# A graph network's sheaf layer: the place of TensorE's adding columns among the vector columns, and the number of one-hot rows VectorE makes on entering a half block

## The chip, the cores and the metric

One core of a Trainium2 chip runs the whole kernel in one launch. The metric is the device time of a run in microseconds (us); the time before is the median of three runs, 8892.39 us (8891.98 to 8900.06).

## What is computed

The reference is four graph layers over 6250 nodes with 16 features and 206250 edges, each layer behind a layer norm and with a residual: a graph convolution, an edge-conditioned convolution, a sheaf layer and an edge-attention layer. Only the sheaf layer is touched. Cut to what matters, it computes for every edge:

```python
h_sd = relu(concat([x[src], x[dst]]) @ W1.T + b1) @ W2.T + b2     # and h_ds with src and dst swapped
F = I - 2 v v^T / |v|^2          # one reflection from h_sd, one from h_ds
L_sd = -F_s^T F_d                # 16 x 16, never formed: two dot products with each vector do
msg_s, msg_d = coef * L_sd @ x[dst], coef * L_sd^T @ x[src]
out = relu(x - sum of msg_s by src - sum of msg_d by dst)
```

## The kernel before, in words

**Tiling.** The edges lie sorted by destination, 1612 for each of the 128 partitions. The sheaf layer walks them in 62 blocks (`NB`) of 26 columns (`J`), a column being 128 edges, and each block in two halves of 13 columns (`JH`). Blocks 0 and 1 are written out, then a loop runs whose turn holds two blocks, and the last blocks are written out again (on VectorE the last 10, on TensorE the last 2). Every engine has its own instruction stream, in order, and waits on semaphores; no planner reorders anything.

**What one half block needs, in order.**
1. GpSimd (POOL) gathers the source rows of 13 columns by 13 indirect DMAs (`sources`, L1990). For the first 55 blocks (`NBL`) it also issues 4 indirect DMAs in each block for the next layer (`lines`, L1999) and adds two small index tensors (`ids_of`, L2007). Only two `got` buffers exist: `sources` waits on `s_msg` until the messages of the same half two blocks ago are made (the semaphore is raised at L2390).
2. VectorE transposes the gathered rows (`turned`, L2293), once the gathers have landed and TensorE has read the tile before.
3. TensorE makes the hidden layer (`hidden`, L2031), ScalarE applies ReLU (L2141), and TensorE makes two vectors for each edge, column by column (`vectors`, bias at L2041, columns at L2043).
4. ScalarE copies the vectors and squares them (L2117, L2118).
5. VectorE makes the messages from them in 12 levels (`messages`, L2307 to L2321) and spreads them to wide rows in 5 more (`widened`, L2345 to L2356). Level 4 is followed by `turned` for the next half: this closes a circle from one half to the next.
6. TensorE adds the wide rows into two PSUM banks by a one-hot row over high node digits, column by column, 6 matmuls for each column (`add`, L2079). Of 13 one-hot rows a half, ScalarE makes 4 (columns 2, 5, 8, 11) and VectorE 9 (`choose`, L2282), which go through a ring of 4 tiles (`NR`). `choose` therefore waits until TensorE has added the column four VectorE rows earlier. These additions lag one block behind the vectors.

**TensorE's order.** One `phase` handles vectors of one half and additions (`sums`) of another: columns 0 to 3 are added, then `hidden`, then columns 4 to 7, then the 13 vector columns with additions of columns 8 to 12 among them; what is left follows. So columns 0 to 3 of one phase stand directly behind the vectors of the phase before.

**VectorE's order.** `half_step` makes one row (`choose`), waits for the copied vectors, and goes through the 17 levels; behind level 4 stands `turned`, behind every even level one more row. Between the half steps stand `sums` (a scan, L2271 and L2272) or `hold` (a scan, L2263), and at the head of a block `fixed` (L2240), which patches the gathered lines.

Of the kernel before, what the change touches and what calls it, by code (L numbers as in the profile page):

```python
# [104 lines left out]
def gnn_kernel(nc, a, out):  # L105
# [29 lines left out]
    with ctx:  # L135
# [132 lines left out]
        def walk(e, n, step, ch=None, per=0, head=0, tail=2):  # L268

            for k in range(head):  # L270
                step(At(k))
            with e.Fori(0, (n - head - tail) // 2) as i:
                if ch:
                    ch.loop(i, 2 * per)
                step(At(head, i))
                step(At(head + 1, i))
            if ch:
                ch.end((n - head - tail) // 2)
            for k in range(n - tail, n):
                step(At(k))  # L280
# [383 lines left out]
        def turn_wait(e, s, value):  # L664


            e.wait_ge(s, value)
            e.sem_inc(s_turns, 1)
# [1191 lines left out]
        NR = 4  # L1860
# [8 lines left out]
        with c:  # L1869
# [59 lines left out]
            with nc.Block() as block:  # L1929
# [90 lines left out]
                @block.tensor  # L2020
                def _(e):
                    e.wait_ge(s_w, 16 * (21 + NPIECE))
                    e.sem_inc(s_acc, NR)

                    def hidden(at, half):

                        turn_wait(e, s_gT, at.of(2, half + 1))
                        turn_wait(e, s_zc, at.of(4, 2 * half + 4))
                        for t in range(4):
                            rows = slice(t * 2 * D, (t + 1) * 2 * D)  # L2030
                            e.matmul(pz[:, t * 512:t * 512 + JH * 2 * D], Wz[rows, :],  # L2031
                                     gT[half].rearrange("p j f -> p (j f)")[rows, :], start=True, stop=True).then_inc(s_z[t], 1)

                    def vectors(at, half, col):

                        if col == 0:
                            turn_wait(e, s_zc, at.of(4, 2 * half + 6))

                            turn_wait(e, s_vcopy, at.of(2, half + 1))
                            turn_wait(e, s_vc, at.of(2, half + 1))  # L2040
                            e.matmul(pv[half][:, 0:JH * 2 * D], ones_b[:, :], b2_rows[:, :], start=True, stop=False,  # L2041
                                     skip_group_check=True)
                        mm = e.matmul(pv[half][:, col * 2 * D:(col + 1) * 2 * D], zT[:, col, :, :].rearrange("p t f -> p (t f)"), W2[:, :],  # L2043
                                      start=False, stop=False, skip_group_check=True)
                        if col == JH - 1:
                            mm.then_inc(s_used, 1)

                    def phase(at, half, sums=()):

                        sums = list(sums)  # L2050
                        for q in sums[:4]:
                            add(*q)
                        hidden(at, half)
                        for q in sums[4:8]:
                            add(*q)
                        rest = sums[8:]
                        for col in range(JH):
                            vectors(at, half, col)
                            if col % 2 and rest:
                                add(*rest.pop(0))  # L2060
                        for q in rest:
                            add(*q)

                    def add(at, j):

                        half, col = divmod(j, JH)
                        if col == 0:
                            turn_wait(e, s_wide, at.of(2, half + 1))
                        if col in BY_ACT:
                            if col == BY_ACT[0]:  # L2070
                                turn_wait(e, s_act, at.of(2, half + 1))
                            hot = hot_act[half][:, BY_ACT.index(col), :]
                        else:
                            n = BY_DVE.index(j)
                            turn_wait(e, s_hot, at.of(JD, n + 1))
                            hot = hot_hi[(at.b * JD + n) % NR]
                        for part in range(NPIECE):
                            for k in range(2):
                                mm = e.matmul(pacc[k][:, 0:HH], wide[at.b][half][:, part, col, :],  # L2079
                                              hot[:, k * HH:(k + 1) * HH],  # L2080
                                              start=False, stop=False, skip_group_check=True)
                        mm.then_inc(s_acc, 1)

                    def step(at):
                        first, second = ([(at, half * JH + j) for j in range(JH)] for half in range(2))
                        if at.k < NB - 1:
                            phase(at.plus(1), 1, first)
                        else:
                            second = first + second
                        if at.k < NB - 2:  # L2090
                            phase(at.plus(2), 0, second)
                        else:
                            for q in second:
                                add(*q)

                    phase(At(0), 0)
                    phase(At(0), 1)
                    phase(At(1), 0)
                    walk(e, NB, step, head=2)
# [105 lines left out]
                def _(e):  # L2205
# [19 lines left out]
                    for c0 in range(0, L, NHI):  # L2225
                        cols = slice(c0, min(c0 + NHI, L))
# [48 lines left out]
                    def choose(at, j):  # L2275

                        n = BY_DVE.index(j)
                        if n >= NR:
                            e.wait_ge(s_acc, at.of(J, BY_DVE[n - NR] + 1 + NR))
                        elif at.k > 0:  # L2280
                            e.wait_ge(s_acc, at.of(J, BY_DVE[n - NR] + 1 + NR - J))
                        e.tensor_scalar(hot_hi[(at.b * JD + n) % NR][:, :], number[:, :], src_hi[:, bass.ds(at.of(J, j), 1)], None,  # L2282
                                        ALU.is_equal).then_inc(s_hot, 1)
# [79 lines left out]
                    def half_step(at, half, chosen=True):  # L2363

                        nxt = at.plus(1)
                        cols = [j for j in BY_DVE if j // JH == half] if chosen else []
                        if at.k < NB - 1:
                            if cols:
                                choose(at, cols.pop(0))
                            e.wait_ge(s_vcopy, nxt.of(2, half + 3))  # L2370
                            e.wait_ge(s_vc, nxt.of(2, half + 3))
                            then = nxt.plus(half)
                            levels = messages(nxt, half)
                            n_msg = len(levels)
                            if nxt.k < NB - 2:
                                levels[0].append(lambda: e.tensor_copy(idx[nxt.b][:, half * JH:(half + 1) * JH],
                                                                       srci[:, bass.ds(nxt.plus(2).of(J, half * JH), JH)]))
                            for k, level in enumerate(levels + widened(nxt, half)):
                                if k == n_msg + 4 and nxt.k >= 2:
                                    e.wait_ge(s_acc, at.of(J, (half + 1) * JH - J + NR))  # L2380
                                for make in level:
                                    n = ch.do(make())
                                if k == 4 and then.k < NB:
                                    turned(then, 1 - half)
                                if cols and k % 2 == 0:
                                    choose(at, cols.pop(0))
                                ch.wait(n)
                                if k == n_msg - 1:
                                    e.sem_inc(s_vfree, 1)
                                    e.sem_inc(s_msg, 1)  # L2390
                                if k == n_msg:
                                    e.sem_inc(s_lo, 1)
                            e.sem_inc(s_wide, 1)
                        for j in cols:
                            choose(at, j)
# [14 lines left out]
                    for half in range(2):  # L2410
                        half_step(At(-1), half, chosen=False)
# [637 lines left out]
```

## Time and profile before

| what | value |
|---|---|
| median of three runs | 8892.39 us |
| the profiled execution, its own time | 8899.45 us |
| its span, first to last instruction | 8897.7 us |
| TensorE busy over the span | 7169.3 us, 81% |
| VectorE busy | 7498.9 us, 84% |
| ScalarE busy | 4806.8 us, 54% |
| GpSimd busy | 6403.7 us, 72% |
| mean granted TensorE clock | 0.897 of full speed |
| sheaf walk, first to last addition | 3113.7 to 5649.4 us |

The times of the table are from the profile page. Busy shares are averages over four layers with different limits, so the sheaf stretch has to be read by itself. In the rows below "issue" stands for idle time in which the engine waited for nothing that the profile shows. The busy time of GpSimd is that of its instructions; the time between two of them is given as idle time.

### The profile page before, as it was taken

The page shows a single profiled execution, that of the slowest core. Times are in us where ns is not written, and L with a number is a line of the kernel's source. Part 1 is how long each engine was busy: PE and PEld are TensorE (multiplying, and loading weights), DVE is VectorE, ACT ScalarE, POOL GpSimd, SP SyncE. Part 2 cuts the span into 40 slices and gives each one's busy share as a digit, 9 for nine tenths or more (in the row PEclk, how much of TensorE's full clock was granted, in tenths as well). Part 3 has the DMA queues.
Part 4 walks back from the last instruction along what each step waited for, and adds up shares of the span by engine and source line. Part 5 has one row for each costly group of instructions (what it writes and reads, how often), then busy time and mean ns, then how long its engine had stood idle before and what let it go on. Part 6 is the DMA issues. An engine that isn't in the chain of part 4 may idle for free. (4 is left out here: it accounts for less than half of the span.)

```text
span 8897.7 us, 135866 instructions
## 1 busy us (share of the span) xinstructions
PE 7169.3 (81%) x35152; PEld 4080.3 (46%) x35152; DVE 7498.9 (84%) x11807; ACT 4806.8 (54%) x7730; POOL 6403.7 (72%) x6335
## 2 busy tenths in 40 slices
PE   3888857888887188888888889488888888888884
PEld 3767744555664055555555555233333333333331
DVE  7999955888888388888888888499999999999997
ACT  5999956677775165666556666233333333333333
POOL 6777767777776677777777777377777777777774
PEclk9999877888887599999999999699999999999997
DMA  4222211211111111111111111122222222222223
GB/s 155 64 62 64 61 42 44 48 47 46 49 46 41 15 31 28 33 28 28 33 28 32 29 28 18 21 72 76 76 78 81 76 76 76 76 76 78 81 76 100
DMA packets 499695, 493.19 MB, mean 55 GB/s; under 512 B 181075, under 2 KB 396906, under 8 KB 498731
## 3 DMA queue, kind: packets, MB, share of 16 engines
q1 hardware_dynamic: 299595, 371.60, 12.5%
q0 software_dynamic: 199904, 119.78, 8.9%
q14 instruction: 171, 1.40, 0.1%
q8 instruction: 25, 0.41, 0.0%
HBM read 240.96 MB, written 249.95 MB: 55 GB/s over the span
## 5 line engine op out<-in xcount | busy, mean ns | idle before, releaser
L2532 POOL DMA_INDIRECT attn_got<-tab,attn_line x1760 | 1919.7, 1091 | 784.3 <-issue 503.8
L1990 POOL DMA_INDIRECT sheaf_got<-tab,sheaf_idx x1612 | 1707.0, 1059 | 488.2 <-issue 472.2
L2585 PE MATMUL attn_q<-attn_X,ident 128*128 128x512 f32 x3520 | 1716.5, 626 | 101.2 <-ACT attn_S L2665 92.5
L2079 PE MATMUL sheaf_acc<-sheaf_hot_hi,sheaf_wide 128*128 128x392 bf16 x6696 | 1359.7, 346 | 278.4 <-DVE sheaf_hot_hi L2282 276.5
L1513 POOL DMA_INDIRECT nnconv_got<-tab,nnconv_idx x1116 | 1087.5, 974 | 345.6 <-issue 313.3
L2585 PEld LDWEIGHTS attn_q<-attn_X,ident 128*128 128x128 f32 x3520 | 651.4, 198 | 1190.8 <-issue 1190.8
L2722 DVE TENSOR_TENSOR attn_T<-attn_w,attn_got 128x1024 f32<-128x1024 f32 x880 | 1054.2, 1219 | 150.8 <-PE attn_w L2576 115.6
L2665 ACT COPY attn_S<-attn_q 128x512 f32<-128x512 f32 x440 | 255.9, 582 | 1530.4 <-PE attn_q L2592 1530.4
L1173 POOL DMA_INDIRECT gcn_got<-tab,gcn_idx x868 | 828.2, 954 | 303.6 <-issue 276.5
L2079 PEld LDWEIGHTS sheaf_acc<-sheaf_hot_hi,sheaf_wide 128*128 128x128 bf16 x6696 | 657.2, 106 | 816.7 <-issue 489.0
L1267 PE MATMUL gcn_acc<-gcn_hot,pieces 128*128 128x512 f32 x2604 | 740.9, 442 | 196.3 <-ACT gcn_hot L1321 131.0
L2576 PE MATMUL attn_w<-src_hi 32*128 32x512 f32 x3520 | 566.8, 715 | 274.6 <-DVE attn_T L2722 273.7
L1197 DVE SCALAR_TENSOR_TENSOR gcn_hot<-gcn_key,key_of,gcn_one 128x512 fp32r<-128x512 f16 x1116 | 750.3, 743 | 4.4 <-DMA gcn_blk<-src_blk 4.4
L1267 PEld LDWEIGHTS gcn_acc<-gcn_hot,pieces 128*128 128x128 f32 x2604 | 541.7, 214 | 325.8 <-issue 204.6
L1747 DVE TENSOR_TENSOR nnconv_prod<-nnconv_w,nnconv_got 128x1024 f32<-128x1024 f32 x434 | 484.6, 1142 | 212.1 <-PE nnconv_w L1551 187.2
L2079 PE MATMUL sheaf_acc<-sheaf_hot_act,sheaf_wide 128*128 128x392 bf16 x2976 | 617.0, 346 | 0.0
L2141 ACT ACTIVATE sheaf_zT<-sheaf_z,sheaf_b 128x832 f32<-128x832 f32 x248 | 223.2, 951 | 728.0 <-PE sheaf_z L2031 728.0
L1566 PE MATMUL nnconv_acc<-nnconv_hot,pieces 128*128 128x512 f32 x1736 | 560.3, 487 | 11.7 <-ACT nnconv_hot L1646 11.7
L2755 DVE SCALAR_TENSOR_TENSOR attn_T<-attn_T,attn_tops 128x1024 f32<-128x1024 f32 x440 | 533.0, 1211 | 0.0
L2762 DVE SCALAR_TENSOR_TENSOR attn_X<-attn_T,attn_X 128x1024 f32<-128x1024 f32 x440 | 526.7, 1218 | 1.3 <-ACT attn_X L2646 1.3
L2282 DVE TENSOR_SCALAR sheaf_hot_hi<-sheaf_number,src_hi 128x784 bf16<-128x784 f16 x1116 | 475.2, 426 | 51.3 <-PE sheaf_acc L2079 31.8
L1358 ACT ACTIVATE gcn_apart<-iota_f,src_lo 128x128 f32<-128x128 f32 x1612 | 491.3, 391 | 0.0
(508 smaller groups left out, 13667.1 us busy)
## 6 DMA issues: line engine op xcount, KB each, us to landing
sums<-attn_S SPq DMA_DIRECT2D x110, 1024.0 KB, 5.2
tops<-attn_S SPq DMA_DIRECT2D x110, 512.0 KB, 3.0
attn_got<-tab,attn_line POOLq DMA_INDIRECT x1760, 2.4
sheaf_got<-tab,sheaf_idx POOLq DMA_INDIRECT x1612
gcn_key<-src_key SPq DMA_DIRECT2D x62, 384.0 KB
gcn_blk<-src_blk SPq DMA_DIRECT2D x62, 384.0 KB
nnconv_got<-tab,nnconv_idx POOLq DMA_INDIRECT x1116
nnconv_key<-src_key SPq DMA_DIRECT2D x62, 256.0 KB
```

The source lines that it names most:

```text
L1173: e.indirect_dma_start(out=got[at.b][:, j, :], out_offset=None, in_=tab[0], in_offset=indices(idx[at.b], j)).then_inc(s_got[at.b], 16)
L1197: hit = e.scalar_tensor_tensor(out=hot[q][:, n, :].rearrange("p (j m) -> p j m", j=GW), in0=key[at.b][:, g, :].rearrange("p (j m) -> p j m ...
L1267: mm = e.matmul(pacc[q][:, :], pieces[:, part, n * NBLK:(n + 1) * NBLK, :].rearrange("p b f -> p (b f)"), hot[q][:, n, :], start=n + part ...
L1513: e.indirect_dma_start(out=got[at.b][:, j, :], out_offset=None, in_=tab[1], in_offset=indices(idx[at.b], j)).then_inc(s_got_of[part][at.b] ...
L1566: mm = e.matmul(pacc[:, :], pieces[:, part, n * NBLK:(n + 1) * NBLK, :].rearrange("p b f -> p (b f)"), hot[q][:, n, :], start=n + part == ...
L1990: e.indirect_dma_start(out=got[at.b][:, j, D:D + T2], out_offset=None, in_=tab[2], in_offset=indices(idx[at.b], j)).then_inc(s_got[half][a ...
L2079: mm = e.matmul(pacc[k][:, 0:HH], wide[at.b][half][:, part, col, :], hot[:, k * HH:(k + 1) * HH], start=False, stop=False, skip_group_chec ...
L2532: e.indirect_dma_start(out=got[at.b][:, 4 * q + n, :], out_offset=None, in_=tab[3], in_offset=indices(ids[:, q, n, :], D + 2)).then_inc(s_ ...
L2576: e.matmul(pw[n // 2][:, n % 2 * 512:(n % 2 + 1) * 512], efT[at.b][n * RW:(n + 1) * RW, q, :], Wc[n * RW:(n + 1) * RW, :], start=True, sto ...
L2585: e.matmul(to, ident[:, :], X[:, q, :, n, :], start=n == 0, stop=False)
L2722: e.tensor_tensor(T[at.b][:, q, :, 2 * half:2 * half + 2, :].rearrange("p t n (i o) -> p n t i o", o=D), pw[half].rearrange("p (n t i o) - ...
L2755: e.scalar_tensor_tensor(out=Tb[:, q, 0, :, :], in0=Tb[:, q, 0, :, :], scalar=1.0, in1=ptop[:, q, None, :].to_broadcast([P, 4, CH]), op0=A ...
```

## The change

Two edits, both in the sheaf layer. In TensorE's `phase` an addition now stands behind vector columns 3, 7 and 11 instead of behind columns 1, 3, 5, 7 and 9. Columns 8, 9 and 10 are added there, and columns 11 and 12 behind the last vector column. In VectorE's `half_step` the first three rows of a half (columns 0, 1, 3) are made before the wait for the vectors, instead of the first alone; the other six follow behind levels 0, 2, 4, 6, 8 and 10, where eight stood behind levels 0 to 14. No instruction is added or removed.

```diff
                         for col in range(JH):
                             vectors(at, half, col)
-                            if col % 2 and rest:
+                            if col % 4 == 3 and rest:
                                 add(*rest.pop(0))
                         for q in rest:
                             add(*q)
@@ half_step
                         if at.k < NB - 1:
-                            if cols:
-                                choose(at, cols.pop(0))
+                            for j in cols[:NR - 1]:
+                                choose(at, j)
+                            cols = cols[NR - 1:]
                             e.wait_ge(s_vcopy, nxt.of(2, half + 3))
                             e.wait_ge(s_vc, nxt.of(2, half + 3))
```

## Rows read from the trace of the kernel before

**Rows 1.** Stretches: PE, PEld, DVE, ACT, POOL busy us (count), PEclk, DMA share, GB/s
```profile
4500.00:5000.00 500.00, 440.20 (x2725) 265.97 (x2727) 423.76 (x1040) 297.32 (x324) 390.99 (x388) 0.94 0.16 30
5326.00:5515.00 189.00, 170.70 (x1042) 101.99 (x1040) 159.54 (x392) 114.08 (x125) 145.78 (x142) 0.92 0.13 19
```

**Rows 2.** Groups of GpSimd, 4500 to 5000 us: busy us, mean ns, idle before
```profile
L1990 POOL DMA_INDIRECT sheaf_got<-tab,sheaf_idx x316 | 338.5, 1071 | 94.5 <-issue 92.7 <-DMA sheaf_line<-in_lines,sheaf_line_at 0.6
...
L1999 POOL DMA_INDIRECT sheaf_line<-in_lines,sheaf_line_at x48 | 47.7, 995 | 14.6 <-issue 14.6
```

**Rows 3.** Waits, 3113 to 5650 us: us in total, times, longest us
```profile
POOL sheaf_got L1990 <- issue: 457.0, 1507, 0.3
...
PE sheaf_acc L2079 <- DVE sheaf_hot_hi L2282: 276.5, 207, 4.3
DVE sheaf_prod L2307 <- ACT sheaf_squares L2118: 130.9, 98, 4.0
DVE sheaf_line L2240 <- issue: 78.5, 24, 3.5
...
DVE sheaf_gT L2293 <- DMA sheaf_got<-tab,sheaf_idx: 9.1, 12, 2.8
...
POOL sheaf_got L1990 <- DVEq L2390: 5.5, 6, 3.4
```

**Rows 4.** Timeline of GpSimd: start us, us, instruction, idle before; the layer's start, mid
```profile
3042.96 0.94 POOL L1990 DMA_INDIRECT sheaf_got<-tab,sheaf_idx  x1 [0.30 <-issue]
...
4532.83 1.57 POOL L1990 DMA_INDIRECT sheaf_got<-tab,sheaf_idx  x1 [0.30 <-issue]
```

**Rows 5.** Timeline of VectorE at the second gather of the group above
```profile
4530.69 2.90 DVE L2356 TENSOR_TENSOR sheaf_wide<-sheaf_bits,sheaf_hot_lo 128x1664 bf16<-128x1664 bf16 x3
```

**Rows 6.** Timeline of GpSimd: the last line gather, and its first wait for VectorE
```profile
5305.84 1.06 POOL L1999 DMA_INDIRECT sheaf_line<-in_lines,sheaf_line_at  x1 [0.30 <-issue]
...
5516.22 1.33 POOL L1990 DMA_INDIRECT sheaf_got<-tab,sheaf_idx  x1 [0.89 <-DVEq L2390]
```

**Rows 7.** Timeline of VectorE: the transpose behind the first gathers without lines
```profile
5325.83 0.61 DVE L2293 STREAM_TRANSPOSE sheaf_gT<-sheaf_got 128x416 f32<-128x416 f32 x1 [0.22 <-DMA sheaf_got<-tab,sheaf_idx]
```

**Rows 8.** Timeline of TensorE, one half block behind the last line gathers
```profile
5442.57 1.16 PE L2079 MATMUL sheaf_acc<-sheaf_hot_hi,sheaf_wide 128*128 128x392 bf16 x6
5445.75 2.12 PE L2079 MATMUL sheaf_acc<-sheaf_hot_hi,sheaf_wide 128*128 128x392 bf16 x6 [2.02 <-DVE sheaf_hot_hi L2282]
...
5450.32 0.98 PE L2031 MATMUL sheaf_z<-sheaf_gT,sheaf_Wz 32*128 32x416 f32 x8
...
5453.23 2.15 PE L2079 MATMUL sheaf_acc<-sheaf_hot_hi,sheaf_wide 128*128 128x392 bf16 x12
5455.32 0.34 PE L2041 MATMUL sheaf_v<-sheaf_b_rows,sheaf_ones_b 3*128 3x416 bf16 x1
...
5462.49 0.75 PE L2043 MATMUL sheaf_v<-sheaf_W,sheaf_zT 128*128 128x32 f32 x6
5463.08 1.16 PE L2079 MATMUL sheaf_acc<-sheaf_hot_hi,sheaf_wide 128*128 128x392 bf16 x6
```

**Rows 9.** Timeline of VectorE, the same half block
```profile
5443.81 1.10 DVE L2307 TENSOR_TENSOR sheaf_prod<-sheaf_vec,sheaf_got 128x416 f32<-128x416 f32 x2 [2.51 <-ACT sheaf_squares L2118]
...
5448.36 0.60 DVE L2293 STREAM_TRANSPOSE sheaf_gT<-sheaf_got 128x416 f32<-128x416 f32 x1
...
5460.28 1.17 DVE L2263 TENSOR_TENSOR_SCAN sheaf_heldT<-sheaf_same_h,sheaf_begunT 128x486 f32<-128x486 f32 x1 [0.32 <-DVE sheaf_wide L2356]
5461.61 0.42 DVE L2282 TENSOR_SCALAR sheaf_hot_hi<-sheaf_number,src_hi 128x784 bf16<-128x784 f16 x1 [0.16 <-DVE sheaf_heldT L2263]
5464.31 1.09 DVE L2307 TENSOR_TENSOR sheaf_prod<-sheaf_vec,sheaf_got 128x416 f32<-128x416 f32 x2 [2.27 <-ACT sheaf_squares L2118]
```

**Rows 10.** Timeline of TensorE, the last vectors of the layer and what follows
```profile
5605.81 0.75 PE L2043 MATMUL sheaf_v<-sheaf_W,sheaf_zT 128*128 128x32 f32 x6
...
5648.55 1.16 PE L2079 MATMUL sheaf_acc<-sheaf_hot_hi,sheaf_wide 128*128 128x392 bf16 x6
```

## What the change should do, and why

> **What bounds the kernel now.** I first read the windows of the sheaf stretch. VectorE is busy 424 of 500 us, TensorE 440, GpSimd 391 [rows 1]. The averages would put GpSimd third, so I then read GpSimd's groups with the idle time before them: its gathers take 338.5 us and the gaps before them 94.5, the line gathers 47.7 and 14.6 [rows 2]. That is 495 of 500 us; the two small additions of each block fill the rest. The reader is to see who ends the gaps: "issue", nothing that the profile shows, 457.0 us in 1507 pieces of at most 0.3 us [rows 3]. This gap of 0.30 stands before a gather even when VectorE does nothing [rows 4], so it is a price of each DMA and no wait. GpSimd therefore works without a pause. Its only waits for messages are 5.5 us in 6 pieces [rows 3], and the first of any length comes at 5516 us [rows 6].
>
> The 316 gathers in 500 us are 12.15 blocks of 26, so GpSimd takes 41.1 us for a block, 20.6 for a half. VectorE waits for gathered rows 12 times, 9.1 us in all [rows 3]: small, but it says that the two run at nearly the same pace, and that GpSimd is never ahead. One such wait stands at 5325.83 us [rows 7], right behind the last line gather at 5305.84 [rows 6] and the 13 gathers that follow it. Up to there **GpSimd sets the time of the layer**. From there on it has 26 DMAs a block instead of 30, 142 of them in 189 us, 1.33 each [rows 1], or 17.3 us a half, and the other engines set the time.
>
> In that last part I read one half block on each engine. From one product of vectors to the next VectorE takes 5464.31 - 5443.81 = 20.5 us [rows 9]. TensorE ends its vectors at 5463.24 and adds one column; in the half shown before that, this column begins at 5442.57, and the next begins only at 5445.75 after a wait of 2.02 us for a row of VectorE [rows 8], because VectorE makes its second row behind level 0, which needs the vectors. Its matmuls then take 2.12 us for a column instead of 1.16 [rows 8]: TensorE sat idle, and works at about half speed; the granted clock of this stretch is 0.92 in the mean [rows 1], so part of it runs at the lower of the two levels, 1.2 of 2.4 GHz. VectorE on its side waits 2.27 to 2.51 us for the squares [rows 9]. This is a circle in which each waits for the other, and both edits are aimed at it.
>
> **The change part by part.** *Two additions move behind the vectors.* Two columns take 5455.32 - 5453.23 = 2.09 us at full speed [rows 8], so the vectors end 2.0 to 2.1 us earlier after `hidden` than before. The additions aren't saved: they fill the time in which TensorE now waits for VectorE's rows.
>
> *Two more rows are made ahead of the wait.* A row takes 0.42 us [rows 9], and overlaps the next one a little. VectorE waits there for the squares anyway, 130.9 us over the layer [rows 3], so two rows of some 0.8 us cost nothing while this wait holds, and if it goes, they still leave two later levels. The added wait: the rows for columns 1 and 3 need columns 9 and 10 of the half before to be added. These now stand behind vector columns 7 and 11, ahead of the last one, and VectorE can't go on without the last one anyway. Queued behind this wait on VectorE are the messages and `turned`, all of which need the vectors too, so I price it at nothing. Were it not covered, it would cost at most one column, 1.05 us.
>
> *The new circle without GpSimd.* From the end of the vectors: copy and squares until the products start, 5464.31 - 5463.24 = 1.07 us; from there to the end of the transpose, 5448.96 - 5443.81 = 5.15; so 6.2 us to the transposed rows [rows 8, 9]. Meanwhile TensorE adds columns 11, 12 and 0 to 3, six at 1.05, 6.3 us, without the idle stretch and its half speed. `hidden` to the vectors' bias is 5455.32 - 5450.32 = 5.0; the vectors with five columns among them took 5463.24 - 5455.32 = 7.9, with three 5.8 [rows 8]. The circle is 6.4 + 5.0 + 5.8 = 17.2 us. VectorE's own work is longer: from its products to the end of the entry row, 5462.03 - 5443.81 = **18.2 us** [rows 9]. So without GpSimd a half takes 18.2 instead of 20.5 us, 2.3 less, 36.4 us a block.
>
> *With GpSimd.* A loop turn costs VectorE another 3.3 us in two blocks (78.5 us in 24 pieces [rows 3]), so its block there is about 38.3 us with the patches. GpSimd's is 41.1. **In the first 55 blocks nothing is gained**: VectorE meets its gathers earlier and waits at `turned`, where it now waits 9.1 us in all, for roughly 2.8 us a block. That wait takes the place of the one removed. No DMA moves past anything on GpSimd's or the SyncE queue.
>
> *What is left* is the part behind 5325.83: blocks 55 to 61, 14 halves, whose last vectors end at 5606.56 [rows 10]. 14 times 2.3 is 32 us. The 43 us behind the last vectors [rows 10] are additions of 39 columns, then 41; there the rows of VectorE for the last block come no earlier than its last spreads, so I take no change. Against that stands one unknown: VectorE needs 18.2 us and TensorE 17.2, so TensorE idles about 1 us a half in front of `hidden`. If its clock falls there as it does after 2 us, two columns cost 1 us more each (2.12 against 1.16 [rows 8]): 14 times 1.5 is 21 us, and 11 us are left. No row shows what an idle of 1 us does; it is half of the one shown, so I take off 4 us and keep both ends. **The sum is 28 us.** The profiled execution would go from 8899.45 to about 8871 us (2 us of it lie outside the span), the median, which stands 7 us lower, from 8892.4 to **8864 us**.
>
> *A price of contact.* GpSimd's gather takes 0.94 us while VectorE rests, and 1.57 beside the spreads [rows 4, 5]. 30 DMAs at 1.25 with their gaps would be 37.5 us; the block takes 41.1, so contact with VectorE costs about 3 us a block. The change keeps the same work on VectorE and moves two rows per half next to a third. That can stretch gathers or relieve them: 0.2 us a half either way is 22 us over 110 halves, and this makes most of my range.
>
> The Trainium skill, page "SBUF — State Buffer", section "Who interferes with whom", says that a VectorE instruction in a two-port mode and a GpSimd instruction lock each other out for the whole instruction, and lists `tensor_scalar`, the form of these rows, among those that can, but not `tensor_tensor`, the form of the spreads. The trace agrees that gathers stretch beside VectorE, but the stretched one above lies beside spreads. By the rule alone the three rows in a run would be what counts; the rival of stretched gathers, below, is what it would give.
>
> **The rivals.** *The full gain.* If GpSimd weren't the bound, 110 more halves would save up to 2.3 us each. But 30 DMAs at 1.25 can't be under 37.5 us a block, so at the very most 55 times 3.6, 198 us, comes on top: 8666. It needs gathers that are never stretched, against 1.57 beside work that all stays [rows 4]. Chance 0.04.
>
> *Nothing moves.* The 14 halves gain under 18 us in all, because TensorE's clock falls in each and VectorE waits for a ring tile: 11 us by the sum above, about 8881. For it speaks that the wait of 1 us isn't excluded as a cause of the low clock. Chance 0.24.
>
> *Stretched gathers, slower.* The three rows in a run take 1.1 us in which a gather could be held as it is beside the spreads, by up to 1.57 - 0.94 = 0.63 us [rows 4]. At two halves in 55 blocks that is 69 us more, less 28: 8933. It decides against the change from 28 / 110 = 0.25 us a half. Against it: the same rows lie beside gathers already, one by one, and GpSimd's pace includes them. Chance 0.08, a third of it inside 0.2%.
>
> **How the numbers follow.** The forecast, 8847 to 8877, has the remaining 0.64. The measurement can tell 0.2%, 18 us: below 8874.6 is faster, above 8910 slower. Of the forecast 0.60 lies below 8874.6, with the full gain 0.64. Within 0.2% are the other 0.04, the 0.24 and 0.03 of the stretched gathers: 0.31. Slower is 0.05. The range 8834 to 8894 takes the forecast, the gain of 11 us and 0.25 us a half of contact either way; it leaves out the full gain and most of the slower rival.
>
> **What would show it.** In the profile of the changed kernel: GpSimd still without a pause up to its last line gather, which stays within 25 us of 5305.84; VectorE's waits for gathers risen from 9 to 100 us or more; TensorE's wait for VectorE's rows fallen from 276.5 to under 80 us; the halves behind the last line gather at 18 to 19 us. If the last line gather comes 100 us earlier, GpSimd wasn't the bound and the gain is larger; if it comes 40 us later, contact has eaten the gain; if the last halves stay at 20 us, the circle was not the one I summed.

## The result

The changed kernel takes 8937.58 us in the median of five runs (8924.82 to 8945.01), the kernel before 8892.39 (8881.44 to 8900.06, five runs). The ratio is 1.0048, 95% interval 1.0037 to 1.0059: the change is **slower by 45 us**, where 28 us of gain were forecast. The profiled execution took 8937.58 us with a span of 8935.8, that is 38.1 more than before.

To see where the time came from I read, on VectorE's timeline of both kernels, when the first product of each half block starts (123 halves; half 0 of the table is the second half of block 0), and took the difference, after minus before:

| half | before, us | after minus before, us |
|---|---|---|
| 0 | 3096.8 | +3.2 |
| 56 | 4245.7 | +39.9 |
| 106 | 5279.8 | +58.3 |
| 122, the last | 5607.6 | +37.6 |

So 55 us are lost in the first 106 halves, 0.52 a half, and 21 are won back in the last 16. The 3 us ahead of half 0 say nothing: there the profiles of this case lie between 1.3 us before and 4.5 us behind the kernel before. Behind the last half 0.5 us are added. In the first stretch the forecast had no change, in the second a gain of 32 us. The waits say what took the place of what. This view is the waits of the changed kernel from 3100 to 5720 us (engine, tile and line, what it waited for: us in total, times, longest); its lines answer to [rows 3].

```profile
PE sheaf_z L2031 <- DVE sheaf_gT L2293: 191.0, 111, 6.2
PE sheaf_acc L2079 <- DVE sheaf_hot_hi L2282: 168.2, 110, 4.5
DVE sheaf_hot_hi L2282 <- PE sheaf_acc L2079: 131.1, 218, 1.9
...
DVE sheaf_line L2240 <- issue: 81.4, 24, 3.8
...
POOL sheaf_got L1990 <- DVEq L2391: 30.0, 38, 3.4
...
DVE sheaf_gT L2293 <- DMA sheaf_got<-tab,sheaf_idx: 5.5, 3, 4.5
...
DVE sheaf_prod L2307 <- ACT sheaf_squares L2118: 1.8, 1, 1.8
```

VectorE's wait for the squares is gone (130.9 before, 1.8 now), as the change meant. In its place stands a wait of the same size: VectorE's rows wait 131.1 us for TensorE to add a column. Before, that wait was 31.8 us in 56 pieces. And the waits for gathers, which were to rise to 100 us or more, fell from 9.1 to 5.5. **GpSimd is no longer what sets the time of the first stretch; VectorE is.** GpSimd's waits for VectorE's messages rose from 5.5 to 30.0 us. Half of that lies behind the last line gather, and before it most pieces are only the 0.30 us that stand before every gather. But from 4763 us on six are longer: GpSimd has run ahead and is held. This is its timeline (start, us, instruction, idle before), one such wait and the last line gather, which answers to the first of [rows 6]:

```profile
4930.84 1.34 POOL L1990 DMA_INDIRECT sheaf_got<-tab,sheaf_idx  x1 [2.15 <-DVEq L2391]
...
5336.57 1.14 POOL L1999 DMA_INDIRECT sheaf_line<-in_lines,sheaf_line_at  x1 [0.30 <-issue]
```

It came 31 us later than before. Some 3 us of these lie ahead of the layer, and 7 are such waits. The other 20 are line gathers that take longer. GpSimd's group of them from 3200 to 5280 us (busy us, mean ns, idle before), first before the change, then after it:

```profile
L1999 POOL DMA_INDIRECT sheaf_line<-in_lines,sheaf_line_at x200 | 204.5, 1022 | 61.0 <-issue 61.0
...
L1999 POOL DMA_INDIRECT sheaf_line<-in_lines,sheaf_line_at x200 | 222.9, 1114 | 61.0 <-issue 57.0 <-DVEq L2391 4.0
```

The 26 other gathers of a block keep their mean (1064 and 1063 ns). So GpSimd's block has grown by 0.3 us, to 41.6 where it isn't held. VectorE's has grown more: read from its products, the mean half of the first stretch (halves 10 to 105) takes 21.15 us instead of 20.64, which is 42.3 a block.

**Where VectorE waits.** Two halves of the last stretch, one behind the other, show the whole mechanism. First VectorE's timeline of the changed kernel, its products and its waits for TensorE:

```profile
5473.12 1.08 DVE L2307 TENSOR_TENSOR sheaf_prod<-sheaf_vec,sheaf_got 128x416 f32<-128x416 f32 x2
...
5481.70 0.42 DVE L2282 TENSOR_SCALAR sheaf_hot_hi<-sheaf_number,src_hi 128x784 bf16<-128x784 f16 x1 [1.24 <-PE sheaf_acc L2079]
...
5484.46 0.42 DVE L2282 TENSOR_SCALAR sheaf_hot_hi<-sheaf_number,src_hi 128x784 bf16<-128x784 f16 x1 [1.15 <-PE sheaf_acc L2079]
...
5494.17 1.08 DVE L2307 TENSOR_TENSOR sheaf_prod<-sheaf_vec,sheaf_got 128x416 f32<-128x416 f32 x2
...
5503.62 0.42 DVE L2282 TENSOR_SCALAR sheaf_hot_hi<-sheaf_number,src_hi 128x784 bf16<-128x784 f16 x1 [0.37 <-PE sheaf_acc L2079]
...
5512.17 1.23 DVE L2282 TENSOR_SCALAR sheaf_hot_hi<-sheaf_number,src_hi 128x784 bf16<-128x784 f16 x3 [0.16 <-DVE sheaf_heldT L2263]
5513.32 1.08 DVE L2307 TENSOR_TENSOR sheaf_prod<-sheaf_vec,sheaf_got 128x416 f32<-128x416 f32 x2
```

The first half takes 5494.17 - 5473.12 = 21.05 us, the second 19.15. The three waits are those of the rows for columns 10 and 12, which now stand behind levels 8 and 10, where they stood behind 12 and 14. Through the ring of four tiles they need columns 4 and 6 to be added. TensorE's timeline of the same two halves shows when these columns come:

```profile
5478.53 1.12 PE L2031 MATMUL sheaf_z<-sheaf_gT,sheaf_Wz 32*128 32x416 f32 x8 [1.85 <-DVE sheaf_gT L2293]
5479.59 2.08 PE L2079 MATMUL sheaf_acc<-sheaf_hot_hi,sheaf_wide 128*128 128x392 bf16 x6
5481.45 1.98 PE L2079 MATMUL sheaf_acc<-sheaf_hot_act,sheaf_wide 128*128 128x392 bf16 x6
5483.27 2.15 PE L2079 MATMUL sheaf_acc<-sheaf_hot_hi,sheaf_wide 128*128 128x392 bf16 x12
...
5499.51 0.98 PE L2031 MATMUL sheaf_z<-sheaf_gT,sheaf_Wz 32*128 32x416 f32 x8 [1.78 <-DVE sheaf_gT L2293]
5500.43 1.17 PE L2079 MATMUL sheaf_acc<-sheaf_hot_hi,sheaf_wide 128*128 128x392 bf16 x6
5501.43 1.16 PE L2079 MATMUL sheaf_acc<-sheaf_hot_act,sheaf_wide 128*128 128x392 bf16 x6
```

Column 4 stands behind `hidden`, and `hidden` waits for VectorE's own transpose. In the first half column 4 ends at 5481.67 and the row starts at 5481.70. So there is a new circle inside the half: transpose, `hidden`, columns 4 to 6, rows for columns 10 and 12, and only then the levels that are left. The first half costs more because TensorE ran slower in it. The windows of the two stretches (length, busy us of PE, PEld, DVE, ACT and POOL with counts, granted clock, DMA share, GB/s), and under them those that answer to [rows 1]:

```profile
5478.50:5485.40 6.90, 6.87 (x33) 3.35 (x33) 4.41 (x15) 5.59 (x6) 3.81 (x4) 0.75 0.07 7
5499.50:5504.60 5.10, 5.09 (x33) 2.68 (x33) 4.49 (x15) 4.03 (x5) 3.75 (x4) 1.00 0.11 9
...
4500.00:5000.00 500.00, 426.75 (x2688) 260.00 (x2688) 425.20 (x1021) 296.50 (x324) 389.67 (x383) 0.96 0.15 30
...
5350.00:5540.00 190.00, 169.82 (x1104) 104.95 (x1103) 172.59 (x412) 119.67 (x132) 141.92 (x134) 0.99 0.13 21
```

The same work takes 6.9 us at a mean granted clock of 0.75, part of it at 1.2 GHz, and 5.1 us at 1.00, which is 2.4 GHz. TensorE idled 1.85 us before the one and 1.78 before the other, so these rows don't say which idle is followed by the lower level. Of the 121 halves whose `hidden` has a row, 28 have a slow column behind it (over 1.5 us); in these VectorE waits 2.1 us each within the levels, 59 us in all, and in the other 93 0.43 each, 40 us. Together that is 99 of the 131.1 us.

### The profile page after: what moved, and what is told of

The parts are those of the page before. It is cut to its first block and busy times, and to the rows that moved or that the text cites. A ratio compares the mean times of both kernels' runs of the same rounds, so it can differ in the third digit from the quotient of the medians.

```text
span 8935.8 us, 135866 instructions
## 1 busy us (share of the span) xinstructions
PE 7142.0 (80%) x35152; PEld 4072.2 (46%) x35152; DVE 7540.6 (84%) x11807; ACT 4806.4 (54%) x7730; POOL 6422.4 (72%) x6335
## 5 line engine op out<-in xcount | busy, mean ns | idle before, releaser
L1990 POOL DMA_INDIRECT sheaf_got<-tab,sheaf_idx x1612 | 1713.5, 1063 | 504.2 <-issue 457.1
L2079 PE MATMUL sheaf_acc<-sheaf_hot_hi,sheaf_wide 128*128 128x392 bf16 x6696 | 1316.0, 341 | 169.5 <-DVE sheaf_hot_hi L2282 168.2
L2282 DVE TENSOR_SCALAR sheaf_hot_hi<-sheaf_number,src_hi 128x784 bf16<-128x784 f16 x1116 | 456.2, 427 | 152.8 <-PE sheaf_acc L2079 131.1
```

The costliest lines, as they stand in the source:

```text
L1990: e.indirect_dma_start(out=got[at.b][:, j, D:D + T2], out_offset=None, in_=tab[2], in_offset=indices(idx[at.b], j)).then_inc(s_got[half][a ...
```

## The experiments

A median is given with its ratio to the kernel before, run beside it on the same chip (medians 8894.0 to 8899.1), and the 95% interval.

**One edit at a time.** `order_alone` keeps VectorE as before and has TensorE's edit alone; `rows_alone` has VectorE's edit alone.

```diff
# order_alone
-                            if col % 2 and rest:
+                            if col % 4 == 3 and rest:
```

> TensorE's order alone, one row on entering as before. Theory 1 (the two rows moved ahead of the wait are what costs: inside the levels they filled gaps between dependent operations, and the later rows now wait for TensorE): VectorE's half goes to about 18.2 us behind the last line gather, GpSimd bounds the loop at about 41 us a block again, and the time falls by 20 to 35 us, to 8857 to 8872. Theory 2 (the order itself is what costs: its waits for the transposed rows and the lower clock behind them, or gathers that VectorE stretches when it runs without pause): no gain, 8900 to 8940.

8860.35 us, 0.9961 (0.9947 to 0.9975), as forecast. Waits of this kernel in the sheaf layer:

```profile
DVE sheaf_gT L2293 <- DMA sheaf_got<-tab,sheaf_idx: 106.6, 49, 4.0
...
DVE sheaf_hot_hi L2282 <- PE sheaf_acc L2079: 21.6, 34, 1.6
```

VectorE's wait for gathers is 106.6 us, where 100 or more had been forecast for the whole change. Behind half 106 it gains 31.4 us on the kernel before (from -6.1 to -37.5), where the sum of the prediction had 32; its halves there take 17.9 us. GpSimd takes 41.2 us a block. So the reading of the bound and the sum for TensorE's order were right.

```diff
# rows_alone
-                            if cols:
-                                choose(at, cols.pop(0))
+                            for j in cols[:NR - 1]:
+                                choose(at, j)
+                            cols = cols[NR - 1:]
```

> Three rows on entering, TensorE's order as before. Theory 1: the two rows add about 0.5 us to VectorE's work in each half and its later rows wait for TensorE, but the vectors still come late, so a part of that lies in the wait for the squares (130.9 us before). The circle of TensorE has no wait for the second row: about 19.3 us a half. VectorE's own 19 us are close to it; with the loop turns the block is 41 to 42 us, and the time lies between 8870 and 8925. Theory 2: if the three rows in a run stretch the gathers, GpSimd's DMAs go from 1.06 to 1.07 us or more here too, and the time is 8920 or more; if the order was the cause, this run gains 15 to 20 us.

8968.44 us, 1.0085 (1.0071 to 1.0099): slower by 74 us, worse than theory 1 had it. Both signs of theory 2 came, the time above 8920 and a mean DMA of 1.08 us. But VectorE waits for gathers only 5.2 us here, and its rows wait 140.9 us for TensorE in 214 pieces; `entry_alone`, below, which has the same three rows in a run, decides against theory 2. The edit of the rows carries the whole loss, and TensorE's order takes some of it back. What in the edit of the rows does it was still open.

**Other places for the six rows.** `late_rows` has both edits, and puts the last three rows behind levels 8, 11 and 12 instead of 6, 8 and 10.

```diff
# late_rows, against the changed kernel
-                                if cols and k % 2 == 0:
+                                if cols and k in (0, 2, 4, 8, 11, 12):
```

> The changed kernel with both edits, but the last three rows of a half stand behind levels 8, 11 and 12 instead of 6, 8 and 10: there the column four rows earlier has long been added, and levels 11 and 12 have gaps that a row can fill. Theory 1: VectorE's waits for TensorE within the levels (about 99 of 131 us) go, a half takes 18.4 to 18.7 us, GpSimd bounds the loop again: 8860 to 8880. Theory 2 (order, or gathers stretched by three rows in a run): stays at 8925 to 8940.

8919.64 us, 1.0028 (1.0018 to 1.0039). The last stretch did what was expected: its halves fell from 19.2 to 18.2 us. The whole did not. The first stretch lost 44 us on the kernel before, but for another reason:

```profile
DVE sheaf_gT L2293 <- DMA sheaf_got<-tab,sheaf_idx: 135.1, 61, 4.4
...
DVE sheaf_hot_hi L2282 <- PE sheaf_acc L2079: 47.2, 77, 1.6
```

VectorE again waits for gathers, so GpSimd is the bound, and it is slower than before: its block takes 42.2 us, and its gathers have a mean of 1112 ns where they had 1064 before. GpSimd's timeline of this kernel shows which:

```profile
4522.52 0.94 POOL L1990 DMA_INDIRECT sheaf_got<-tab,sheaf_idx  x1 [0.30 <-issue]
4523.76 1.03 POOL L1990 DMA_INDIRECT sheaf_got<-tab,sheaf_idx  x1 [0.30 <-issue]
...
4538.40 1.63 POOL L1990 DMA_INDIRECT sheaf_got<-tab,sheaf_idx  x1 [0.30 <-issue]
```

and this is VectorE's at those moments:

```profile
4522.85 1.12 DVE L2282 TENSOR_SCALAR sheaf_hot_hi<-sheaf_number,src_hi 128x784 bf16<-128x784 f16 x3 [0.27 <-PE sheaf_acc L2079]
...
4538.19 1.02 DVE L2345 TENSOR_TENSOR sheaf_hot_lo<-sheaf_lows,sheaf_low 128x1664 bf16<-128x1664 bf16 x1
```

Beside three rows in a run gathers take 0.94 to 1.03 us. Beside the comparison of low digits (L2345) this one takes 1.63. From 3200 to 5280 us 99 gathers of this kernel meet that comparison, and 87 of them take over 1.5 us; in `order_alone` 190 meet it and none does. The work is the same; only the moment at which a gather meets it has moved.

`old_levels` has both edits, and leaves the six rows where they stood before.

```diff
# old_levels, against the changed kernel
-                                if cols and k % 2 == 0:
+                                if cols and k in (4, 6, 8, 10, 12, 14):
```

> The changed kernel, both edits, with the last six rows of a half back at the levels they had before: 4, 6, 8, 10, 12 and 14. Three rows on entering stay. Theory 1a (the cost is that the six rows came two levels earlier, where their tile is still unread because TensorE has not yet added the column four rows earlier): VectorE's waits for TensorE fall from 131 to under 50 us, a half behind the last line gather takes 18.0 to 18.5 us, GpSimd bounds the loop, and the time is 8855 to 8880, as with the order alone. Theory 1b (the three rows on entering cost by themselves): a half stays at 19 us and the time above 8910.

8851.37 us, 0.9952 (0.9939 to 0.9966): **faster than both kernels**, and 86 us faster than the changed one by one line. Its waits:

```profile
DVE sheaf_gT L2293 <- DMA sheaf_got<-tab,sheaf_idx: 72.1, 30, 3.5
...
DVE sheaf_hot_hi L2282 <- PE sheaf_acc L2079: 14.6, 20, 1.6
```

The wait for TensorE is 14.6 us instead of 131.1, and GpSimd is the bound again at 40.9 us a block. The slow columns behind `hidden` are still there, in 28 halves as in the changed kernel, and VectorE's rows within the levels wait for none of them. So it is the places of these rows that make VectorE pay for TensorE's clock, not the clock alone.

`entry_alone` has the three rows on entering, the old places for the others and TensorE's old order.

```diff
# entry_alone: rows_alone, and
-                                if cols and k % 2 == 0:
+                                if cols and k in (4, 6, 8, 10, 12, 14):
```

> TensorE's order as before, three rows on entering, the last six rows at the levels they had before (4 to 14). Theory 1a (only the six rows that came earlier cost): without them the three rows take TensorE's wait for the second row away and cost nothing else; TensorE's circle is about 19.3 us a half, and the time is 8865 to 8895, not above before. If three rows on entering cost by themselves with this order, where column 10 is added later against the vectors, it is 8910 or more.

8886.67 us, 0.9993 (0.9984 to 1.0002). Three rows on entering cost this kernel no time. They aren't free for VectorE: with TensorE's new order its half behind the last line gather takes 18.5 us with them (`old_levels`) and 17.9 without (`order_alone`). But it isn't what sets the time here. `rows_alone`, 82 us above it, differs from it only in the places of the six.

**GpSimd relieved.** In four kernels the four line gathers of a block leave GpSimd, and SyncE loads fixed rows with one plain DMA in their place; the next layer therefore reads wrong lines, with the same work. The edit, cut to what matters:

```diff
# before_sync_lines, after_sync_lines, order_sync_lines, late_sync_lines; SyncE:
+                    def load_lines(at):
+                        e.wait_ge(s_free[at.b], at.half(1, 1))
+                        e.dma_start(line[at.b].rearrange("p m q n f -> p (m q) (n f)"),
+                                    a["lines"][0:2 * NP2 * P, :].rearrange("(p k) f -> p k f", p=P)).then_inc(s_ln[at.b], 16)
...
# GpSimd, in lines():
-                        for m in range(2):
-                            for q in range(NP2):
-                                e.indirect_dma_start(...)
+                        e.sem_inc(s_free[at.b], 1)
```

> The kernel before, with the four line gathers of each block left out on GpSimd; SyncE loads as many bytes of fixed rows into the same tiles, so the next layer reads wrong lines. GpSimd has 26 DMAs a block, about 35 us. If GpSimd is the bound before by a little, as the prediction has it, while the circle of VectorE and TensorE needs about 40.9 us (four halves of 19.7, 19.6, 19.5 and 22.3 us with one loop turn), the time falls by 5 to 25 us. If GpSimd was the bound by much, it falls by 60 us or more. If it was none, no change.

8881.61 us, 0.9981 (0.9971 to 0.9990): 17.5 us less. Without GpSimd as the bound the kernel before gains little, since its halves 10 to 105 still take 20.45 us in the mean, against 20.64. So GpSimd was the bound there by a hair.

> TensorE's order alone with the same relief. By theory 1 VectorE has 18.2 us a half and about 38.5 us a block with its loop turns, and GpSimd's 35 us no longer cover that: the time falls by 120 to 170 us against before, to 8720 to 8770. By theory 2 (the order costs) it stays above 8860.

8751.12 us, 0.9831 (0.9815 to 0.9848): 148 us less than before, 109 less than `order_alone`. With TensorE's order VectorE has time to spare, 2.0 us in each of the 55 blocks where the prediction had summed 2.8, and GpSimd was what held it.

> The changed kernel with the same relief of GpSimd. If VectorE's own work bounds it now (theory 1), the time stays within 10 us of the changed kernel, 8925 to 8945. If gathers stretched by VectorE bound it (theory 2), it falls by 60 us or more, as 4 of 30 DMAs are gone in 55 blocks.

8918.46 us, 1.0021 (1.0012 to 1.0031): 19 us less than the changed kernel, a little more than expected. Were GpSimd its bound, as it is in `order_alone`, some 109 would have come. VectorE's halves 10 to 105 stay nearly as they are, 21.03 us in the mean against 21.15, and it waits for no gather. Whatever the longer line gathers cost the changed kernel lies within these 19 us. Against `order_sync_lines`, from which only the edit of the rows divides it, it is 167 us slower: that is what this edit costs where GpSimd is out of the way, 1.4 us a half.

> late_rows with the four line gathers of a block left out on GpSimd and replaced by plain loads of fixed rows, as in the other runs of that name. late_rows has no waits within the levels, but its gathers are longer (mean 1.093 us against 1.063 with the order alone) and VectorE waits for them 135 us. If stretched gathers are all that is left of its cost, it now falls to 8750 to 8790, near the order alone with the same relief (8751). If the moved rows cost VectorE time in other ways, it stays above 8830.

This is `late_rows` so relieved: 8745.14 us, 0.9831 (0.9816 to 0.9846), a little below what was expected, the same as `order_sync_lines` and 174 less than `late_rows`. Everything that `late_rows` lost against `order_alone` was GpSimd's time.

**The meeting of gathers and rows.** `order_phase` is `order_alone` with the last three of VectorE's eight later rows behind levels 12, 13 and 14 instead of 10, 12 and 14, so that two rows move; only one row is made on entering.

```diff
# order_phase: order_alone, and
-                                if cols and k % 2 == 0:
+                                if cols and k in (0, 2, 4, 6, 8, 12, 13, 14):
```

> TensorE's order alone, one row on entering, but the eight rows stand behind levels 0, 2, 4, 6, 8, 12, 13 and 14 (10 left out), so the comparison of low digits (L2345) comes about 0.35 us earlier behind the transpose, as in late_rows. No row waits and nothing else moves. If gathers stretch by where they fall beside that comparison, the mean of a line or row gather goes from 1.063 to 1.08 us or more, and the time from 8860 to 8885 to 8915. If stretching came from the rows in a run on entering, the time stays at 8855 to 8870.

8881.19 us, 0.9983 (0.9974 to 0.9992): 21 us above `order_alone`, smaller than expected but with the expected sign. GpSimd's groups from 3200 to 5280 us (busy us, mean ns, idle before), of `order_alone`

```profile
L1990 POOL DMA_INDIRECT sheaf_got<-tab,sheaf_idx x1313 | 1409.8, 1074 | 392.5 <-issue 375.5 <-DMA sheaf_line<-in_lines,sheaf_line_at 11.3
```

of `order_phase`

```profile
L1990 POOL DMA_INDIRECT sheaf_got<-tab,sheaf_idx x1300 | 1412.7, 1087 | 388.6 <-issue 375.7 <-DVEq L2390 7.9 <-DMA sheaf_line<-in_lines,sheaf_line_at 3.0
```

and of `late_rows`

```profile
L1990 POOL DMA_INDIRECT sheaf_got<-tab,sheaf_idx x1280 | 1423.5, 1112 | 382.6 <-issue 373.2 <-DMA sheaf_line<-in_lines,sheaf_line_at 9.4
```

The mean gather lengthens by 13 ns, 0.34 us for the 26 of a block, and GpSimd's block goes from 41.2 to 41.5 us. That is some 17 of the 21 us; the rest is VectorE's, whose halves behind the last line gather take 18.1 to 18.6 us. Moving one row by two levels and one by a single level, without three rows in a run anywhere, is enough to stretch the gathers. But here the long ones hardly grow in number: 110 take over 1.5 us, where 104 did, 100 of them beside the spreads and 10 beside the low digits. What grows is the number that take 1.05 to 1.15 us, from 108 to 213. So the places set the length, and no single instruction does; a rule that gives the length from the places was not found.

## Why the prediction was wrong

**The bound now: right.** GpSimd's time for 30 DMAs sets the first 55 blocks of the kernel before, and does so in `order_alone` (wait for gathers 106.6 us) and `old_levels` (72.1). Before, it did so by little: relieved of the line gathers that kernel gains 17.5 us.

**Two additions move: right.** The sum of 32 us for the halves without lines was 31.4 in `order_alone`. The 4 us taken off for the clock weren't needed there: its halves took 17.9 us, below the 18.2 of the sum. That the gain isn't larger is because the first half there still waits for its gathers and takes 22.0 us; that the two cancel is luck. The forecast of 8864 us is the time of TensorE's edit alone, 8860.

**Two more rows ahead of the wait: wrong, the step that failed.** The prediction priced it at nothing and looked only at the rows for columns 0, 1 and 3, whose tiles are free early. It did not look at the six that are left. Since `half_step` hands out one row behind each even level, taking two from the list brings each of the six two places, four levels, forward. The last two came ahead of the columns that free their tiles, and those columns stand behind `hidden`. The price is 99 us of waits within the levels, 0.8 us a half. With what the rows on entering cost (next paragraph) it makes VectorE's half 21.15 us, above GpSimd's 20.8, and so costs 55 us in the first 106 halves; `old_levels` undoes it with one line. The wait that was named, for columns 9 and 10 at the entry, was rightly priced at nothing: the rows for columns 1 and 3 wait once each, 1.4 us of the 131.1. Another 16.8 are the first row's wait for column 7, which was 19.4 us before.

**"VectorE's own work 18.2": too low for this change.** It was read from a half with one row on entering. In the last stretch a half takes 17.9 us in `order_alone`, 18.5 in `old_levels` and 19.15 here. One part of the difference is that a row between two operations of which one needs the other is nearly free. In `order_alone` a row stands between the low digits and the subtraction that follows:

```profile
5473.30 1.02 DVE L2345 TENSOR_TENSOR sheaf_hot_lo<-sheaf_lows,sheaf_low 128x1664 bf16<-128x1664 bf16 x1
5474.24 0.42 DVE L2282 TENSOR_SCALAR sheaf_hot_hi<-sheaf_number,src_hi 128x784 bf16<-128x784 f16 x1
5474.57 0.37 DVE L2353 TENSOR_TENSOR sheaf_sent<-sheaf_sent,sheaf_bits 128x208 f32<-128x208 f32 x1
```

From the one to the other takes 1.27 us. In the changed kernel, without the row:

```profile
5486.09 1.02 DVE L2345 TENSOR_TENSOR sheaf_hot_lo<-sheaf_lows,sheaf_low 128x1664 bf16<-128x1664 bf16 x1
5487.26 0.38 DVE L2353 TENSOR_TENSOR sheaf_sent<-sheaf_sent,sheaf_bits 128x208 f32<-128x208 f32 x1 [0.15 <-DVE sheaf_hot_lo L2345]
```

1.17: taking the row away saved 0.10 us of its 0.42. The two times are the medians of the layer as well. On entering, three rows take 5513.32 - 5512.17 = 1.15 us in the half shown and 1.01 in the median of 122 halves, where one takes 0.34, so two more cost 0.34 to 0.41 each. That is the step from 17.9 to 18.5 us; the step from there to 19.15 is the waits behind levels 8 and 10. The prediction's cover, the wait for the squares, was gone with TensorE's edit (4.5 us left in `order_alone`, 1.8 in the changed kernel), and with it the reason for a price of nothing.

**The rival of stretched gathers** had nearly the right time, 8933 us, and the wrong mechanism. It let three rows in a run stretch the gathers. But `entry_alone` with its three rows isn't slower, and the 37 gathers of the changed kernel that lie beside rows for 0.75 us or more take 946 ns in the mean, as beside an idle VectorE (0.94 [rows 4]). What did get longer are the line gathers, 20 us of GpSimd's time, and they keep the length of before in `old_levels` (1026 ns), which has the three rows too; so it comes with the places of the six. It stood behind VectorE's longer half, and relief from all of GpSimd's line gathers gave back only 19 us. The sentence of the Trainium skill on which the rival leaned (page "SBUF — State Buffer", section "Who interferes with whom") says that `tensor_scalar` can enter a two-port mode; no row here shows the rows holding a gather for their whole length. The same section of the Trainium skill also says that a VectorE instruction with two inputs in SBUF contends with a GpSimd instruction that reads SBUF. The 1.63 us beside the low digits and the 1.57 beside the spreads [rows 4, 5] go with that; which port it is no run here shows. The stretch was then found in `late_rows`, where it cost 59 us against `order_alone`. That gathers lengthen and cost this much was right in the prediction; what lengthens them was not.

**What would show it.** Of the four signs two failed (waits for gathers, the last line gather within 25 us), one half (TensorE's wait for rows fell from 276.5 to 168.2 us, not below 80) and one nearly held (last halves at 19.1 instead of 18 to 19). The forecast's sentence "if it comes 40 us later, contact has eaten the gain" would have misled here: it came 31 us later, 20 of them by contact, while VectorE's products in the same stretch came 55 later for another reason.

## What to carry to other kernels

When an edit takes items from the head of a list that a schedule hands out by position, every item behind them moves too: write down for each its new place, what frees its buffer, and when that comes. A row that VectorE makes between two dependent operations cost 0.10 us here and one in a run 0.34 or more, so free places can be worth more than an early start. And two engines within a few per cent of each other must be priced together: 0.5 us a half on the one that was second made it first.

## What the hardware showed unexpectedly

The pace of GpSimd's indirect gathers depends on where they meet VectorE: with the same instructions on both engines and the six later rows moved by one to four levels, the mean gather went from 1056 ns (`old_levels`) to 1112 (`late_rows`), which is 40.9 to 42.2 us a block and 68 us of the kernel's time. TensorE's lower clock level followed an idle of 1.85 us in one half and not one of 1.78 us in the next; it came behind `hidden` in 27 or 28 of 121 halves in each of three kernels (changed, `order_alone`, `old_levels`). VectorE's rows waited 59 us in those of the changed kernel and not at all in those of `old_levels`.
